# First loop: the feed-forward bias is added in the bank by TensorE

## The diff under test

The expansion of a tile gets a second product, accumulated into the same bank: a diagonal matrix of the rows' inverse scales (f32) times the bias, which lies in all partitions. ScalarE's gelu then reads the bank itself, with the row's scale as its own scale. VectorE's pass is gone, and so are the two tiles it wrote. VectorE computes the inverse of the scales, GpSimd the four diagonals, each once a group at the start of a step. The banks are handed back to TensorE by the gelu instead of by VectorE's pass.

```diff
--- before.py
+++ after.py
@@ -267,7 +267,7 @@
     c_loaded = [sem(f"a_c_loaded{n}") for n in range(2)]
     a_names = ("stats rstd xn spec spec_copied qk kk_copied prod corr top ev exp weights mix ct ct_copied vt vt_copied "
                "rows rows_copied mixed mixed_copied out x1")
-    b_names = "mv r1 amax scale q qt qt_copied h hb gelu sq amax2 scale2 q2 q2t q2t_copied product x2 xb2"
+    b_names = "mv r1 amax scale q qt qt_copied h inverse diagonal gelu sq amax2 scale2 q2 q2t q2t_copied product x2 xb2"
     ma = {n: sem("a_" + n) for n in a_names.split()}
     mb = {n: sem("b_" + n) for n in b_names.split()}
     with ExitStack() as ctx:
@@ -306,7 +306,8 @@
         xr = sb("b_xr", [P, GT, D])
         qb = [sb(f"b_q{n}", [P, GT, D], BF16) for n in range(2)]
         qt = [sb(f"b_qt{n}", [P, GT * P], BF16) for n in range(2)]
-        hb = [sb(f"b_hb{n}", [P, FF]) for n in range(2)]
+        inv = sb("b_inverse", [P, GT])
+        diag = sb("b_diagonal", [P, GT, P])
         ge = [sb(f"b_gelu{n}", [P, GT, FF]) for n in range(2)]
         junk = sb("b_junk", [P, 2, FF])
         ssq = sb("b_ssq", [P, GT])
@@ -364,12 +365,18 @@
                 pool.tensor_tensor(mix[k][:].rearrange("p b (h e) -> p b h e", e=8), rep(wts[:], 2, 16),
                                    rep(s.headmask.rearrange("p (h e) -> p h e", e=8), 1, NSEQ), ALU.mult).then_inc(ma["mix"], 1)
 
+            def diagonal(g):
+                pool.wait_ge(mb["inverse"], g + 1)
+                wait(pool, mb["h"], 4 * g)
+                pool.tensor_tensor(diag[:], rep(s.ident, 1, GT), rep(inv[:], 2, P), ALU.mult).then_inc(mb["diagonal"], 1)
+
             def row_scale(g, k):
                 pool.wait_ge(mb["mv"], g + 1)
                 pool.tensor_tensor(tmp[:], mv[:, :, 1], s.one_eps[:, 0:GT], ALU.mult)
                 pool.drain()
                 pool.tensor_scalar(tmp[:], tmp[:], EPS * EPS, None, ALU.add)
                 pool.drain()
+                wait(pool, mb["gelu"], 4 * (g - 1))
                 pool.tensor_tensor(rr[:], tmp[:], s.mhalf[:, 0:GT], ALU.pow)
                 pool.drain()
                 pool.wait_ge(mb["amax"], g + 1)
@@ -401,6 +408,8 @@
                 pool.tensor_scalar(deq2[k][:], deq2[k][:], s.bit_ws[:, 1:2], None, ALU.mult).then_inc(mb["scale2"], 1)
 
             def step(i, k):
+                if a := at(i, k, -3):
+                    diagonal(a[0])
                 if a := at(i, k, -1):
                     spread(a[0], a[1])
                 if a := at(i, k, -2):
@@ -505,17 +514,13 @@
                 last.then_inc(mb["x2"], 1)
 
             def hidden(g, k):
+                for j in range(GT):
+                    dve.wait_ge(mb["gelu"], 4 * g + j + 1)
+                    dve.tensor_reduce(am2[:, j:j + 1], ge[k][:, j, :], AX.X, ALU.max, apply_absolute_value=True).then_inc(mb["amax2"], 1)
+
+            def invert(g, k):
                 dve.wait_ge(mb["scale"], g + 1)
-                for j in range(GT):
-                    n = 4 * g + j
-                    dve.wait_ge(mb["h"], n + 1)
-                    wait(dve, mb["gelu"], n - 1)
-                    dve.scalar_tensor_tensor(hb[j % 2][:], HB[j % 2][:], deq[k][:, j:j + 1], s.bit_b1[:], ALU.mult, ALU.add).then_inc(mb["hb"], 1)
-                    if j:
-                        dve.wait_ge(mb["gelu"], n)
-                        dve.tensor_reduce(am2[:, j - 1:j], ge[k][:, j - 1, :], AX.X, ALU.max, apply_absolute_value=True).then_inc(mb["amax2"], 1)
-                dve.wait_ge(mb["gelu"], 4 * g + 4)
-                dve.tensor_reduce(am2[:, 3:4], ge[k][:, 3, :], AX.X, ALU.max, apply_absolute_value=True).then_inc(mb["amax2"], 1)
+                dve.reciprocal(inv[:], deq[k][:]).then_inc(mb["inverse"], 1)
 
             def quantise_hidden(g, k):
                 dve.wait_ge(mb["scale2"], g + 1)
@@ -530,6 +535,8 @@
                 dve.tensor_scalar(q2[k][:], ge[k][:], ROUND, None, ALU.subtract).then_inc(mb["q2"], 1)
 
             def step(i, k):
+                if a := at(i, k, -3):
+                    invert(a[0], a[1])
                 if a := at(i, k, -1):
                     weigh(a[0])
                 if a := at(i, k, 0):
@@ -567,11 +574,11 @@
                 act.activation(kk[h][:], KK[:].rearrange("p (b c) -> p b c", b=4), ACT.Copy).then_inc(ma["kk_copied"], 1)
 
             def gelu(g, k, j):
-                act.wait_ge(mb["hb"], 4 * g + j + 1)
+                act.wait_ge(mb["h"], 4 * g + j + 1)
                 if j == 0:
                     wait(act, mb["q2"], g - 1)
                     wait(act, mb["scale2"], g)
-                act.activation(ge[k][:, j, :], hb[j % 2][:], ACT.Gelu).then_inc(mb["gelu"], 1)
+                act.activation(ge[k][:, j, :], HB[j % 2][:], ACT.Gelu, scale=deq[k][:, j:j + 1]).then_inc(mb["gelu"], 1)
 
             def square(g, k, j):
                 act.wait_ge(mb["gelu"], 4 * g + j + 1)
@@ -647,7 +654,7 @@
                 pe.wait_ge(ma["xn"], g + 1)
                 pe.wait_ge(c_loaded[k], 32 * (i + 1))
                 if at(i, k, -4):
-                    pe.wait_ge(mb["hb"], 4 * at(i, k, -4)[0] + 4)
+                    pe.wait_ge(mb["gelu"], 4 * at(i, k, -4)[0] + 4)
                 for j in range(GT):
                     wait(pe, ma["spec_copied"], 4 * g + j - 1)
                     pe.matmul(SP_B[j % 2][:, 0:256], xn[k][:, j, :], s.dft_q, start=True, stop=True)
@@ -714,8 +721,11 @@
                     pe.wait_ge(mb["qt_copied"], g + 1)
                     if at(i, k, 0):
                         pe.wait_ge(ma["spec_copied"], 4 * at(i, k, 0)[0] + 4)
-                wait(pe, mb["hb"], 4 * g + j - 1)
-                pe.matmul(HB[j % 2][:], qt[p][:, P * j:P * j + P], s.bit_w1[:], start=True, stop=True).then_inc(mb["h"], 1)
+                wait(pe, mb["gelu"], 4 * g + j - 1)
+                pe.matmul(HB[j % 2][:], qt[p][:, P * j:P * j + P], s.bit_w1[:], start=True, stop=False)
+                if j == 0:
+                    pe.wait_ge(mb["diagonal"], g + 1)
+                pe.matmul(HB[j % 2][:], diag[:, j, :], s.bit_b1[:], start=False, stop=True).then_inc(mb["h"], 1)
 
             def turn_hidden(i, k, g, p, r):
                 pe.wait_ge(mb["q2"], g + 1)
```

## What the kernel has to compute

```python
def act_quant(x):
    scale = 127.0 / jnp.clip(jnp.max(jnp.abs(x), axis=-1, keepdims=True), 1e-05)
    q = jnp.clip(jnp.round(x * scale), -128.0, 127.0) / scale
    return x + jax.lax.stop_gradient(q - x)
def bitlinear(x, w, b):
    xq = act_quant(rmsnorm(x))
    wq = weight_quant(w)
    return jnp.einsum('bsd,fd->bsf', xq, wq) + b
h = bitlinear(x, w1, b1)                    # 128 -> 512
h = jax.nn.gelu(h, approximate=False)
return bitlinear(h, w2, b2)                 # 512 -> 128
...
x = x + _L0_xattn_ref(_layernorm(x, axis=-1), ctx_1024, ctx_1024, ...)
x = x + _L0_ffn_ref(_layernorm(x, axis=-1), L0_ffn_w1, L0_ffn_b1, L0_ffn_w2, L0_ffn_b2)
x = x + _L1_xattn_ref(ctx_1024, _layernorm(x, axis=-1), ...)
x = x + _L1_ffn_ref(_layernorm(x, axis=-1), ...)
```

## Baseline

| | |
|---|---|
| time before, median of 3 (lowest to highest) | 2036.11 us (2031.35 to 2039.4) |
| profiled execution: its time, its span | 2037.24 us, 2035.4 us |
| PE (TensorE) / DVE (VectorE) / ACT (ScalarE) / POOL (GpSimd) busy, share of the span | 74% / 75% / 61% / 48% |
| 100 to 450 us, first loop: DVE busy in each 50 us | 40.9 to 45.3 us |
| same stretch: PE busy in each 50 us | 36.7 to 41.1 us |
| same stretch: ACT busy in each 50 us | 24.7 to 31.6 us |
| same stretch: granted clock, share of full speed | 0.80 to 0.90 |

### One profiled run, no edit

One profiled execution on the slowest core, in us unless ns is written; L12 is line 12 of the kernel. 1 busy time (PEld: TensorE's weight loads), 2 busy tenths in 40 slices (PEclk: granted clock), 3 DMA queues, 4 the chain that ended last, 5 costly groups with the idle time before them and its releaser, 6 DMA issues. The chain is left out here.

```text
span 2035.4 us, 53731 instructions
## 1 busy us (share of the span) xinstructions
PE 1500.8 (74%) x17117; PEld 1284.2 (63%) x17117; DVE 1536.5 (75%) x4527; ACT 1250.1 (61%) x3753; POOL 984.6 (48%) x1306
## 2 busy tenths in 40 slices
PE   4877777874499999999999999994122217888870
PEld 4766666753488888888888888883122216676760
DVE  3689888887699999999999999985444445556656
ACT  1355545654599999999999999993110005555540
POOL 0244343443465556666555666643555553444550
PEclk7988788885799999999999999996555558999985
DMA  7433212300000000000000000000000012222218
GB/s 197 177 116 125 111 72 111 125 1 1 11 8 7 5 5 4 5 5 5 5 5 5 4 5 5 3 2 11 31 32 29 29 37 72 63 64 64 63 36 248
DMA packets 101770, 96.89 MB, mean 48 GB/s; under 512 B 13256, under 2 KB 87276, under 8 KB 101504
## 3 DMA queue, kind: packets, MB, share of 16 engines
q1 hardware_dynamic: 84544, 74.19, 11.4%
q0 software_dynamic: 8640, 16.87, 2.6%
q10 hardware_dynamic: 8448, 4.20, 0.7%
HBM read 39.29 MB, written 56.83 MB: 47 GB/s over the span
## 5 line engine op out<-in xcount | busy, mean ns | idle before, releaser
L843 POOL TENSOR_TENSOR c_p<-c_p,c_rden 128x512 f32<-128x512 f32 x256 | 266.5, 1041 | 293.0 <-DVE c_rden L880 293.0
L953 ACT ACTIVATE c_p<-bank,c_nmax 128x128 f32<-128x128 f32 x1024 | 362.6, 377 | 0.1
L1344 POOL DMA_INDIRECT moe_outputs<-e_y,e_rows x142 | 145.4, 1024 | 163.7 <-DVE e_y L1373 128.3
L953 ACT ACTIVATION_READ_ACCUMULATOR c_p<-bank,c_nmax 128x1 f32 x1024 | 223.6, 218 | 0.0
L872 DVE TENSOR_REDUCE c_nmax<-bank 128x4 f32<-128x512 f32 x256 | 174.9, 683 | 61.1 <-PE bank L102 59.2
L1393 ACT ACTIVATE e_h<-bank,moe_b 128x256 f32<-128x256 f32 x284 | 122.0, 468 | 124.7 <-PE bank L102 102.3
L100 PE MATMUL bank<-c_kvT,qk_fused 128*128 128x128 f16 x1024 | 185.8, 220 | 1.6 <-ACT c_kvT L932 1.4
L101 PE MATMUL bank<-c_kvT,qk_fused 128*128 128x128 f16 x1024 | 185.8, 220 | 0.0
L102 PE MATMUL bank<-c_kvT,qk_fused 128*128 128x128 f16 x1024 | 185.8, 220 | 0.0
L1108 POOL DMA_INDIRECT moe_slots<-r_rows,r_pos x128 | 128.1, 1000 | 109.1 <-DVE r_pos L1199 74.7
L1284 PE MATMUL bank<-const,r_xn 128*128 128x128 f32 x64 | 17.8, 434 | 209.3 <-DVE r_xn L1135 209.3
(11 more groups left out here) (293 smaller groups left out, 6391.4 us busy)
## 6 DMA issues: line engine op xcount, KB each, us to landing
moe_slots<-slot_fill SPq DMA_DIRECT2D x66, 516.0 KB, 5.3
e_rows<-moe_slots SPq DMA_DIRECT2D x71, 129.0 KB
f_z<-moe_outputs SPq DMA_DIRECT2D x32, 256.0 KB, 5.0
moe_w<-in_L_ffn_W SPq DMA_DIRECT2D x16, 256.0 KB, 5.9
x<-in_x SPq DMA_DIRECT2D x16, 256.0 KB, 3.2
a_ctx<-in_ctx SPq DMA_DIRECT2D x32, 128.0 KB, 3.2
c_ctx<-in_ctx SPq DMA_DIRECT2D x128, 32.0 KB, 2.0
out_x<-x ACTq DMA_DIRECT2D x16, 256.0 KB, 4.8
```

Of the source, the lines that this page charges most:

```text
L843: pool.tensor_tensor(pr[r % 4][:], pr[r % 4][:], rep(rden[r % 4][:], 2, P), ALU.mult).then_inc(m["pn"], 1)
L953: last = act.activation(pr[r % 4][:, h, :], SB[r % 2][:, P * h:P * h + P], ACT.Exp, bias=nmax[r % 4][:, h:h + 1], accum_out=den[r % 4][:, ...
L1344: pool.indirect_dma_start(s.z, bass.IndirectOffsetOnAxis(ap=xr[t % XBUF][:, h, 2 * D:ROW].bitcast(U32), axis=0), ys[t % YBUF][:, h, :], No ...
```

## A guess before measuring

The prediction took the first loop's chain through three engines, lengthened by four added TensorE products, to set the step: about 3 us more, 45 to 50 us over 16 steps, giving 2080 us, range 2045 to 2105 us.

## Timing with the edit

The edit cost 2.1% of the run time.

After the change the kernel takes 2078.99 us (median of 4 runs, 2071.47 to 2091.01); before, 2037.55 us in the runs beside it. The ratio of the means is 1.0214, 95% interval 1.0157 to 1.0272: slower by about 44 us.

What follows compares the result with a forecast made beforehand.

Steps and rivals of the forecast that it cites:

- VectorE's work alone does not set the step: First loop: if VectorE's work alone set the step, 2.8 us in each of 16 groups, 45 us in all, would be saved.
- The first two products push back ScalarE's second copy, the table load and the first gelu by 2 us: Between the hidden rows' two transposes: 2.2 us more, moving the copy's end from 306.18 to near 308.2, first gelu near 310.1.
- The other two, which now wait for a gelu, push back the mixing of values and with it the last gelu: End of the stretch: 2 x (0.4 + 1.1) us before mixing; last maximum ends near 316.3 to 317 instead of 313.18.
- No later wait can give the time back, so a step grows by about 3 us: After the stretch, VectorE's normalisation, needed by TensorE's next step, follows; no later wait recovers time, about 3 us a step.
- Somewhat less at the loop's ends: First loop's ends: the growth, 45 to 50 us over 16 steps, was to be somewhat smaller there.
- The way to the other side: First loop: gelus run ahead, products fit TensorE's idle time, stretch shrinks by most of 2.8 us; about 1998 us; chance 0.12.

## Review

### Why the prediction was right, and where its errors cancelled

The main cause of the loss is TensorE's four added products in every step (1.24 us each on average from 150 to 450 us), which stand in its order ahead of work that ScalarE waits for. The kernel took 2078.99 us, 1.0214 of the time before; without the products, and otherwise unchanged, it took 2036.11 us, 0.9958 of it. About 32 of the 44 us go away when TensorE does the second half of its transposes ahead of the first two products, with all four kept (2051.68 us): most of the loss goes with the place of these two, not with TensorE's total work. With these two left out, and the other two in their place, it took 2049.65 us, about the same.

- "VectorE's work alone does not set the step": right. VectorE got rid of 3.0 us of bias pass a group and waits 5.4 us longer for gelus.
- "The first two products push back ScalarE's second copy, the table load and the first gelu by 2 us": right in the mechanism, too large in size. In the mean of the expansions from 150 to 450 us the first gelu came 6.14 instead of 5.28 us after the quantisation, 0.9 us later. (In one step of each trace it was 7.56 against 4.83, but there TensorE took 1.06 us for the first half of the transposes after and 0.62 before.) The forecast kept the 0.62 us that the first gelu had waited for VectorE's pass in the step it was read from; after, the gelu follows the table load at once (load from 323.05 to 324.33 us, gelu from 324.35). Its 2.2 us for two products had also become 2.0 in the sum. With these two products left out the kernel took 2049.65 us.
- "The other two, which now wait for a gelu, push back the mixing of values and with it the last gelu": right. From the first gelu to the last maximum it took 7.1 us in the mean, against 5.1 before. With these two left out the kernel took 2059.59 us. The forecast let TensorE go on at the start of the first gelu and spend 3.0 us on the two expansions; in one step it went on 0.74 us after that start (325.09) and needed 2.3 us, in the step before that, where the granted clock fell to 0.50, 4.0 us (292.15 to 296.14). The stretch from the end of the quantisation to the end of the last maximum grew by 3.7 us in the steps compared and by 2.9 us in the mean (10.37 to 13.23); 3.1 to 3.8 us had been forecast.
- "No later wait can give the time back, so a step grows by about 3 us": right for most steps, wrong for some. The mean of all 15 intervals between copies of correlations grew by 2.11 us. The first three, in which no hidden rows are transposed yet, did not grow; of the other twelve, nine grew by 3.5 us in the mean and three by 0.2. Those three had taken 30.5 us before, 3 us more than the steps next to them: in each of them, at the start of the loop's body, which holds two steps, VectorE stood still twice with no releaser in the trace. The lines at the first of these places, before and then after:

```profile
234.97 0.19 DVE L460 TENSOR_REDUCE a_wsum<-a_ew 128x8 f32<-128x32 f32 x1 [3.10 <-issue]
...
237.36 0.42 DVE L470 TENSOR_REDUCE a_weights<-a_hit 128x64 f32<-128x256 f32 x1 [1.16 <-issue]
```

```profile
245.01 0.18 DVE L523 RECIPROCAL b_inverse<-b_deq 128x4 f32<-128x4 f32 x1 [0.60 <-issue]
```

  Before, the three places cost 3.10 + 1.16, 3.34 + 1.01 and 3.27 + 1.01 us, 12.9 us in all; after, at most the 2.2 us of issue time ahead of the new first instruction. That is some 11 us given back, a term that the forecast did not have. The only DMA queue that moved anything at the first of these places is one of instructions; from 225 to 245 us of before (packets, MB, share):

```profile
q14 instruction: 4, 0.03, 0.5%
```

  Its four packets fell at about 231, 233, 235 and 238 us, around the two stalls (VectorE stood still until 234.97 and again until 237.36). In the same place after, from 235 to 260 us, that queue moves nothing; over the whole execution its packets went from 76 to 60, and they are 60 in all four experiments too. The Trainium skill ("Runtime: NRT & Kernel Launch", section "Instruction fetch mechanics") says that a taken branch whose target is outside the instructions held forces a fetch before execution can go on. The trace agrees so far: the packets and the stalls of about 4.3 us sit at the start of the loop's body, and both went together. That VectorE's body became short enough to stay held is argued, not tried.
- "Somewhat less at the loop's ends": wrong for the end. The last three expansions, from the last copy of correlations to the loop's end, lost 13.0 us (76.3 to 89.3), 4.3 us each in the mean; without the added products this part took 77.9 us. TensorE has little to do there, and seven of the twelve products took 1.66 to 1.91 us. In the last expansion after (timeline of TensorE, then the busy times of PE, PEld, DVE, ACT and POOL in two stretches, with the granted clock as PEclk):

```profile
542.18 1.03 PE L738 MATMUL bank<-ident_bf,b_q 128*128 128x128 bf16 x8 [8.55 <-DVE b_q L535]
...
543.44 1.91 PE L728 MATMUL bank<-bit_b,b_diagonal 128*128 128x512 f32 x2
...
545.57 1.91 PE L728 MATMUL bank<-bit_b,b_diagonal 128*128 128x512 f32 x2 [0.22 <-issue]
...
551.30 1.02 PE L728 MATMUL bank<-bit_b,b_diagonal 128*128 128x512 f32 x2
```

```profile
541.00:548.00 7.00, 5.59 (x20) 3.18 (x22) 1.13 (x1) 1.02 (x1) 0.00 (x0) 0.50 0.00 0
549.90:553.00 3.10, 3.00 (x22) 1.81 (x22) 1.97 (x3) 2.94 (x8) 0.00 (x0) 1.00 0.00 0
```

  After 8.55 us of idle time TensorE works at a granted clock of 0.50, the lower of its two levels (1.2 GHz), and the two products between the transposes take 1.91 us each; at 1.00, some 5 us later, 1.02. VectorE waited 7.85 us for the first gelu there, which came 7.14 us after the quantisation; in the same expansion before it came after 3.75 us.

The misses have opposite signs. Three us for each of 16 groups are 48 us; the loop lost 43.1. The three steps that were rid of their stalls and the first group's, which did not grow, fell some 12 us short of that sum, and 1.6 us were gained ahead of the first copy of correlations; the nine other steps and the last three expansions went some 8 us beyond it. That 2080 us forecast and 2079 measured lie so close is in part luck.

The way to the other side that had been named, gelus running ahead of VectorE for a gain of nearly 40 us, was not there to be had: with no added products at all the kernel was only about 9 us faster than before, and some 11 us of vanished stalls are in that. ScalarE's chain of copies, table load, gelus and squares was already about as long as VectorE's part, and by these traces only work taken off that chain would have shortened the stretch; that is argued, and was not tried.

### What to carry to other kernels

A pass taken off the busiest engine is worth only what its removal shortens in the chain it stands in. Here the engine that took over the work was less busy, but the work came into its order ahead of results that others waited for. Before moving work to an engine in a fixed order, look at what stands behind the new place and who waits for it: with the same four products the kernel was about 32 us faster when the awaited transposes went first. Products that wait for another engine, and stretches in which TensorE is mostly idle, need their own sum, at the clock that their rows show: here the same product took 1.02 us at a granted clock of 1.00 and 1.91 at 0.50.

### What the runs showed of the hardware beyond that

The diagonals slow VectorE where they overlap with it. In a step after, GpSimd's product of the identity and the inverse scales ran from 338.24 to 339.28 us, and a VectorE product of 32 columns that started at 338.49 ended at 339.32:

```profile
338.24 1.04 POOL L371 TENSOR_TENSOR b_diagonal<-const,b_inverse 128x512 f32<-128x512 f32 x1 [3.71 <-DVE b_inverse L523]
...
338.49 0.83 DVE L473 TENSOR_TENSOR a_ev<-a_ew,a_wsum 128x32 f32<-128x32 f32 x1
```

The mean of this VectorE product, from 150 to 450 us, went from 192 ns before to 820 ns after, 0.6 us a step; another, of the scales (`b_qs<-b_qs,b_rr`), fell from 795 to 574 ns. The Trainium skill ("SBUF — State Buffer", section "SBUF: two separate sides") says that the two engines share a port pair by an exclusive lock: of a VectorE operation with two SBUF inputs and a GpSimd operation that reads SBUF, whichever starts first holds it for its whole instruction, and the other is blocked. The trace agrees: in each step from 150 to 450 us the VectorE product started after GpSimd's and ended 0.05 us behind it. No run here took the diagonals away while keeping the rest, so what this costs in the kernel's time is open.

The gelu itself took 684 ns from the bank with a scale for each row, against 625 ns from SBUF without one, for the same 128x512 elements; which of the two differences makes the 59 ns was not taken apart.
